# A decoder kernel: two weight transfers moved from SP's queue to ACT's, and the key-value product placed ahead of the first folds

**Profiler page.** One profiled execution on the slowest core, in us unless ns is written; L12 is line 12 of the kernel. 1 busy time (PEld: TensorE's weight loads), 2 busy tenths in 40 slices (PEclk: granted clock), 3 DMA queues, 4 the chain that ended last, 5 costly groups with the idle time before them and its releaser, 6 DMA issues.

```text
span 116.5 us, 2186 instructions; the slowest of 8 cores (110.1 to 116.5 us)
## 1 busy us (share of the span) xinstructions
PE 106.2 (91%) x686; PEld 82.2 (71%) x686; DVE 57.1 (49%) x179; ACT 47.5 (41%) x101; POOL 29.7 (26%) x36
## 2 busy tenths in 40 slices
PE   4863999899999999998999979999999997989980
PEld 1453765887797899958999829949545877974670
DVE  3543174286665413446987254845552683234232
ACT  2205163645465743286772000889111424630110
POOL 0221081200000000159984069923011000002010
PEclk9995558999999999999999999988888888888885
DMA  2899699999999400000000000000000000000000
GB/s 59 113 268 194 186 358 350 323 311 321 365 332 349 194 6 0 0 0 6 0 3 0 0 0 8 0 0 0 0 0 0 6 0 3 0 0 0 6 0 23
DMA packets 2875, 11.01 MB, mean 95 GB/s; under 512 B 440, under 2 KB 1456, under 8 KB 2224
## 3 DMA queue, kind: packets, MB, share of 16 engines
q1 hardware_dynamic: 2720, 10.79, 30.4%
q10 hardware_dynamic: 144, 0.09, 0.3%
HBM read 10.81 MB, written 0.07 MB: 93 GB/s over the span
## 4 chain that ended last, share of the span: by engine, by line
PE 80%; DMA 6%; DVE 4%; issue 3%; SPq 2%; POOLq 1%; POOL 0%; DVEq 0%; ACT 0%; ACTq 0%
PE psum L325 44%; DMA xat_sb<-xat 6%; PE psum L551 5%; PE psum L496 5%; PE psum L549 5%; PE psum L480 3%; PE psum L669 3%; PE psum L570 2%; PE psum L345 2%; PE psum L734 2%; PE psum L527 2%; PE psum L339 1%; PE psum L562 1%; SPq L294 1%; PE psum L468 1%
## 5 line engine op out<-in xcount | busy, mean ns | idle before, releaser
L325 PE MATMUL psum<-warm_b 128*128 128x512 bf16 (+1 forms) x69 | 20.2, 437 | 1.9 <-DVE warm_b L830 1.5
L325 PEld LDWEIGHTS psum<-warm_b 128*128 128x128 bf16 x69 | 7.4, 110 | 9.8 <-issue 8.6
L1325 POOL TENSOR_TENSOR rstd<-ag,half_n 128x1 f32<-128x1 f32 x6 | 3.3, 555 | 42.4 <-DVE ag L809 42.4
L551 PE MATMUL psum<-v_l,p_l 128*128 128x65 f32 x48 | 9.7, 286 | 0.0
L549 PE MATMUL psum<-v_c,p_c 120*128 120x65 f32 x48 | 9.2, 276 | 0.0
L919 DVE TENSOR_REDUCE nmax<-psum 128x4 f32<-128x992 f32 x6 | 7.1, 1190 | 3.4 <-PE psum L480 3.3
L325 PE MATMUL psum<-hT,moe_sb 128*128 128x128 f32 (+1 forms) x68 | 8.3, 278 | 0.0
L549 PEld LDWEIGHTS psum<-v_c,p_c 120*128 120x128 f32 x48 | 8.0, 201 | 0.4
L325 PEld LDWEIGHTS psum<-hT,moe_sb 128*128 128x128 f32 (+1 forms) x68 | 7.8, 189 | 0.1
L551 PEld LDWEIGHTS psum<-v_l,p_l 128*128 128x128 f32 x48 | 7.7, 202 | 0.0
L1145 ACT ACT_TABLE_LOAD x5 | 6.4, 1283 | 2.3 <-DVE v L841 2.3
(11 more groups left out here) (231 smaller groups left out, 229.6 us busy)
## 6 DMA issues: line engine op xcount, KB each, us to landing
xat_sb<-xat SPq DMA_DIRECT2D x4, 512.0 KB, 10.3
ret_sb<-ret SPq DMA_DIRECT2D x1, 2048.0 KB, 26.0
xat_sb<-xat SPq DMA_DIRECT2D x1, 1280.0 KB, 13.6
down_sb<-down SPq DMA_DIRECT2D x1, 1152.0 KB, 21.1
moe_sb<-moe SPq DMA_DIRECT2D x1, 1104.0 KB, 15.9
moe_sb<-moe SPq DMA_DIRECT2D x1, 1024.0 KB, 17.9
rows_sb<-rows SPq DMA_DIRECT2D x1, 632.0 KB, 12.5
ffn_sb<-ffn SPq DMA_DIRECT2D x1, 512.0 KB, 12.2
```

The costliest lines, as they stand in the source:

```text
L325: return mm(out, w, m, start=True, stop=True)
L551: last = mm(out, p_l[u % 2][:, at:at + S], v_l[a][:, 4 * u + j, :], start=False, stop=True, skip_group_check=True)
```

**Starting point.**

| | before |
|---|---|
| time, 3 runs | 115.25 us (114.97 to 115.34) |
| profiled execution, span of its slowest core | 116.5 us |
| its spans, all cores | 110.1 to 116.5 us |
| busy PE / DVE / ACT / POOL | 91% / 49% / 41% / 26% |
| chain that ended last | PE 80%, DMA 6%, DVE 4%, issue 3% |
| DMA in the first 17.5 us, six slices of 2.9 us | 59, 113, 268, 194, 186, 358 GB/s |

**Task.**

```python
x = x + _L0_attn_ref(_layernorm(x), ...)
x = x + _L0_xattn_ref(ctx_1024, _layernorm(x), ...)

# linear attention: 16 heads of 8
kernel = lambda z: jax.nn.elu(z) + 1.0
Q = kernel(x @ Wq.T + bq); K = kernel(x @ Wk.T + bk); V = x @ Wv.T + bv
KV = jnp.einsum('bthd,bthe->bhde', K, V)
Z = 1.0 / (jnp.einsum('bthd,bhd->bth', Q, K.sum(axis=1)) + 1e-06)
out = jnp.einsum('bthd,bhde->bthe', Q, KV) * Z[..., None]
return out @ Wo.T + bo

# cross attention: 16 heads of 64, keys and values from the context and from ln
q = ln @ Wq * scale
k, v = split(concatenate([xn, ln]) @ Wkv)
out = softmax(q @ k.T) @ v
```

**Patch.** ACT issues the transfers of q0, k0 and of v of `xat0`, 512 KB each, right behind `con`, as two transfers with the same semaphores; SP's list loses them. On TensorE, the key-value product with its two waits comes ahead of the folds 0 and 1, where it came between these and the folds 2 and 3. The computation is the same.

```diff
@@ sync @@
             piece(lin, lin_d, LIN, "wk", "wv", "lin_in")
             piece(lin, lin_d, LIN, "block", "experts", "block_in")
             piece(rows, rows_d, ROWS, "bo", "bo", "bo_in")
-            piece(xat0, xat0_d, XAT0, "q0", "k0", "qk0_in")
-            piece(xat0, xat0_d, XAT0, "v", "v", "v0_in")
             piece(xat0, xat0_d, XAT0, "q1", "k1", "qk1_in")
@@ tensor @@
-            folds(0, (0, 1))
-
             pe.wait_ge(s["la_vf"], 1)
             pe.wait_ge(s["la_kf"], 1)
             one(bank(3, D + 1), k_f[:], v_1[:]).then_inc(s["la_kvsum"], 1)
 
+            folds(0, (0, 1))
             folds(0, (2, 3))
@@ scalar @@
             act.dma_start(con[:], con_d).then_inc(s["con_in"], 16)
+            for first, last, done in (("q0", "k0", "qk0_in"), ("v", "v", "v0_in")):
+                lo, hi = XAT0[first][0], sum(XAT0[last])
+                act.dma_start(xat0[:, lo:hi], xat0_d[:, lo:hi]).then_inc(s[done], 16)
 
             act.wait_ge(s["ones_ok"], 1)
             load_table(ACT.Exp)
```

**Predicted.** TensorE was taken to set the pace in the first 21 us, waiting for lin and fold weights. 1.75 us saved less 1.3 us for late lin gave 0.45 us, 115.25 to 114.8 us, range 113.5 to 116.5 us.

**After the run.** New time over old: 1.0337, so slower.

The kernel became slower: 119.05 us (118.49 to 119.54, 4 runs) against 115.11 us before (4 runs, those of the table above among them). The ratio is 1.0337, with an interval of 1.0294 to 1.038: 3.9 us.

What follows compares the result with a forecast made beforehand.

Steps and rivals of the forecast that it cites:

- The wait that the change removes: TensorE, first 21 us: its 1.75 us wait for the first fold weights goes, saving 1.75 us if lin stays on time.
- The lateness of lin: Loading stretch: ACT's 1 MB, issued before lin on shared DMA engines, delays lin by 1.3 us, taken off the saving.
- The rate: DMA engines while loading: 267 GB/s, read between 6 and 7 us, so 1 MB takes 3.9 us.
- The share: Of ACT's 3.9 us, 0.9 fits the idle stretch; a little under half of the other 3.0, 1.3 us, precedes lin.
- little slack: TensorE after the denominator: little slack later, so most of the 1.75 us saved would reach the end.
- The strongest way to the other side: DMA queues: ACT's large rows alternate with lin's until all are through; lin 3.0 us late, kernel 116.5 us; slower overall 0.35.
- The clock: Clock 0.50 between 10 and 11 us: longer idle may prolong it, denser work shorten it; both set to nothing.

**Why the prediction was wrong.**

The main cause of the 3.9 us: the two pieces, 1 MB together, were asked for ahead of bias and lin (the biases and the weights of linear attention), which the first real work needs, and the DMA engines moved no more for it: on the slowest core 207 GB/s from 4 to 11 us, before and after. There the first product with lin started at 13.84 us instead of 7.58, in the median of the cores at 12.54 instead of 7.72. With the transfers moved alone, the kernel took 3.2 us more than before on its chip (interval 0.6% to 4.9% slower), and with the order of TensorE's work changed alone 0.4 us less (interval from 2.4% faster to 1.8% slower).

**The wait that the change removes: right in kind, a little too large.** The prediction said that TensorE would no longer wait 1.75 us for the fold weights and that up to that much could be saved if lin stayed on time. The wait is gone, and from the first product with lin to the denominator the cores now take 5.3 us in the median where they took 6.5: 1.2 us saved. The 1.75 us was one core's wait; over the eight cores it ran from nothing to 2.56 us, with a median of 1.4. The two halves of the change don't add up here. With the order alone this stretch took 5.2 us, 1.2 saved, though the fold weights landed as before; with the transfers alone 5.6 us, 0.9 saved, since lin was then so late that the fold weights had landed.

**The lateness of lin: the mechanism right, the size wrong, and this is the step that failed.** The prediction named as the price that lin, sharing the DMA engines with ACT's 1 MB, would land late, but charged 1.3 us where 4.8 us (median; 6.3 on the slowest core) were measured. Two terms of that were mis-sized:

- The rate. It took 267 GB/s, read from one microsecond, so 3.9 us for 1 MB. From 4 to 11 us the engines of the slowest core moved 1.45 MB at 207 GB/s, before and after alike. At that rate 1.05 MB (2 x 128 rows of 4096 bytes) takes 5.1 us.
- The share. It let "a little under half" stand ahead of lin, after 0.9 us had vanished in an idle stretch. In fact nearly all of it stood ahead: from 4 to 11 us ACT's queue moved 0.98 MB and SP's 0.47. Between 4 and 5 us only about 0.1 MB more moved than before. 5.1 us for the whole megabyte, the estimate by this rate, stands beside 4.8 measured in the median. On the slowest core itself 6.3 were measured, and the 1.2 us beyond the estimate stay unexplained.

Then the sum follows. lin 4.8 us later, less 1.2 us saved behind it, puts the denominator 3.8 us later (the medians of the single stages don't add up exactly), hT, the tile from which the first cross attention starts, 3.55 us later and the end 3.9 us later. TensorE had no slack behind it to absorb that, much as the prediction said ("little slack"): from the start of hT to the end, every core that kept the clock at 1.00 until the last few microseconds took 92.6 to 92.8 us, before and after alike.

**The strongest way to the other side: the right one, also too small.** "ACT's large rows take turns with lin's until all are through" was priced at 3.0 us of lateness and 116.5 us. A count of rows would have shown it to be the likeliest case: ahead of lin's end SP's queue holds 120 rows of ctx, 128 of bias and 128 of lin, ACT's 256 rows of the two pieces, so with turns by rows ACT's are used up before lin's last. That is a rule of thumb, and the packets don't show strict turns: between 5 and 7 us SP's queue moved 60 packets, ACT's 102. Its 3.0 us were too small because it, too, used 267 GB/s and let 0.9 us of the megabyte fit into the idle stretch. The Trainium skill (DMA: Bandwidth & Descriptors, "Queues, rings and completion order") says that each DMA engine goes round its queues packet by packet; the two queues' packets do mix in the trace, but whether this rule sets the shares is not shown. The same section says that the write which signals a transfer's end waits for all earlier writes of its engine, of other queues too. No run here takes that apart from the bytes themselves.

**Second queue or order of the bytes?** Both readings of the failure were open after the trace. With the same 1 MB ahead of bias and lin in SP's own queue, lin started at 12.93 and, in a repetition, 12.48 us, as late as with the change, and the kernel took 2.8 and 2.3 us more. With ACT issuing the same transfers only after x had landed, behind SP's request for lin, lin started at 7.04 us; the kernel was still 0.8 us slower, since a 64 KB transfer issued at that moment landed 7.2 to 8.3 us after its issue on seven cores (4.3 to 5.2 before); on the one core where ACT's issue began 0.27 us behind it, it landed after 4.6. With a quarter of the bytes in as many rows lin was a fifth as late. So the bytes that are asked for ahead of, or beside, a small transfer set its lateness, not the engine that asks. SP also needed longer to issue lin (0.90 us before, 1.3 to 2.85 after); that isn't needed for the loss, as on one core with the transfers moved alone it took 0.90 us and lin was 3.7 us later than on the same core with the order alone, but what it adds elsewhere is not taken apart.

**The clock: set to nothing, right on the slowest core, a small miss on the others.** On the slowest core the granted clock stood at 0.50 (1.2 GHz) from about 8.3 to 18.6 us before and from about 9.1 to 19.4 us after (from the means of the 1 us windows), behind idle time of TensorE in both. In the first 25 us, over all cores, two stood at 0.50 for about 10 us before, three for 3.4 us and three never; after, four for about 10 us, one for 13.7, one for 6.8 and two never. The two that never fell wrote hT at 22.75 and 22.97 us. That is still 2.7 to 2.9 us later than the median of 20.05 before, so the clock accounts for roughly 0.9 of the 3.55 us or less (an estimate, from these and the median of 23.60 after), and late lin for the rest.

What stays open: whether one queue costs a little less than two, what SP's longer issues add, and whether the order alone is faster; its interval reached 2% to either side.

**What to carry to other kernels.**

While this kernel loads all its weights, the DMA engines are full (a share of 0.92 from 4 to 11 us); moving a transfer to another engine's queue did not raise their rate on the slowest core and put its bytes ahead of everything small that was issued later. Price such a move by all its bytes, divided by the rate over the whole loading stretch, and charge it to the first transfer that compute waits for. A large transfer on a second queue should be issued only after the requests for all the small ones that are needed first, the last of them included. No kernel here does that throughout; the nearest is the one core on which the 64 KB transfer was asked for 0.27 us ahead of ACT's and landed after 4.6 us.

**What the runs showed of the hardware that was not expected.**

Issuing isn't free when much is already asked for. SP's two issues for lin took 0.90 us before, 2.56 us with ACT's megabyte asked for beside them (1.3 to 2.85 over the cores), and 4.04 us on one core with that megabyte ahead of them in SP's own queue (1.1 to 4.2 over the cores of two executions). On the slowest core of the change, SP's later issues moved back with it: the first `xat` piece of its list was issued at 6.95 us, where SP had begun its three `xat` pieces at 3.85.

Being asked for at the same moment is already too late. The 60 KB of ctx took 4.6 us to land instead of 2.3, although SP issued them at 1.51 us, together with ACT's first piece at 1.50.
